# Moving attention scores ahead of a result's turn, and laying a final sum out by row tile

**Trace summary.** One profiled execution on the slowest core, in us unless ns is written; L12 is line 12 of the kernel. 1 busy time (PEld: TensorE's weight loads), 2 busy tenths in 40 slices (PEclk: granted clock), 3 DMA queues, 4 the chain that ended last, 5 costly groups with the idle time before them and its releaser, 6 DMA issues.

```text
span 895.8 us, 18258 instructions
## 1 busy us (share of the span) xinstructions
PE 763.2 (85%) x5083; PEld 629.3 (70%) x5083; DVE 578.2 (65%) x1663; ACT 478.4 (53%) x1311; POOL 358.6 (40%) x593
## 2 busy tenths in 40 slices
PE   4878999998999997789999999999678999999900
PEld 2435666666988994458888888888567888888700
DVE  4945555537996556835555775875569778888722
ACT  5455333356676655566666666665154666666500
POOL 0210000001884333411211444774887436666741
PEclk9979999998999999868999999998769999999955
DMA  7100000000230008998000000000001367777655
GB/s 221 25 27 1 0 0 0 0 1 15 79 87 6 0 0 253 360 359 265 2 1 1 3 1 20 26 18 20 30 25 51 128 210 273 268 269 272 228 180 158
DMA packets 64663, 86.94 MB, mean 97 GB/s; under 512 B 8833, under 2 KB 51358, under 8 KB 64351
## 3 DMA queue, kind: packets, MB, share of 16 engines
q1 hardware_dynamic: 59263, 75.46, 25.8%
q0 software_dynamic: 5344, 10.80, 3.8%
HBM read 24.66 MB, written 37.19 MB: 69 GB/s over the span
## 4 chain that ended last, share of the span: by engine, by line
PE 50%; DVE 15%; issue 11%; POOL 10%; ACT 8%; DMA 3%; SPq 2%; DVEq 0%; ACTq 0%; POOLq 0%
POOL rows_by_expert L781 5%; PE ps L1041 5%; PE ps3a L1082 3%; PE ps3b L1095 2%; POOL rows_by_token L811 2%; PE ps3b L991 2%; PE ps3a L991 2%; PE ps L981 2%; PE ps3a L981 2%; DVE hT L664 2%; DVE arena L1777 2%; PE ps L903 1%; PE ps3b L925 1%; DMA xrow<-rows_by_expert 1%; PE ps3a L932 1%
## 5 line engine op out<-in xcount | busy, mean ns | idle before, releaser
L811 POOL DMA_INDIRECT rows_by_token<-yrow,homei x93 | 90.9, 978 | 61.7 <-DVE yrow L1906 34.3
L1377 ACT CAST h_hi<-h_f 128x384 fp32r<-128x384 f32 x86 | 44.1, 513 | 73.9 <-DVE h_f L1888 63.7
L1326 ACT ACTIVATE arena<-ps3a,arena 128x141 f32<-128x141 f32 x192 | 55.5, 388 | 24.8 <-DVE arena L1777 24.7
L1777 DVE TENSOR_REDUCE arena<-ps3a 128x2 f32<-128x282 f32 x96 | 38.9, 446 | 45.1 <-PE ps3a L1082 45.1
L692 POOL TENSOR_TENSOR mg_low<-tvc,mg_high 128x256 fp32r<-128x256 f32 x64 | 46.2, 740 | 44.1 <-DVE mg_high L1519 44.1
L1041 PEld LDWEIGHTS ps<-arena 128*128 128x128 f32 x512 | 60.1, 193 | 0.0
L1041 PE MATMUL ps<-arena 128*128 128x17 f32 x512 | 59.7, 259 | 0.0
L1911 DVE TENSOR_TENSOR h_lo<-h_f,h_hi 128x384 fp32r<-128x384 f32 x86 | 48.8, 567 | 14.1 <-ACT h_hi L1377 12.4
L685 POOL COPY arena<-xn 128x141 f32 (+1 forms) x32 | 9.7, 306 | 119.4 <-PE ps3b L926 100.7
L1305 ACT ACTIVATE arena<-ps,vec,cst 128x141 f32<-128x141 f32 x32 | 15.1, 470 | 64.6 <-PE ps L1062 58.8
L745 POOL COPY arena<-arena 128x104 f32<-128x104 f32 x32 | 8.7, 271 | 90.9 <-ACT arena L1328 90.9
(11 more groups left out here) (430 smaller groups left out, 2717.3 us busy)
## 6 DMA issues: line engine op xcount, KB each, us to landing
rows_by_expert<-zeros SPq DMA_DIRECT2D x1, 18915.0 KB, 58.7
wb<-wparts SPq DMA_DIRECT2D x31, 512.0 KB, 2.9
wb<-wparts SPq DMA_DIRECT2D x31, 256.0 KB
xrow<-rows_by_expert SPq DMA_DIRECT2D x31, 195.0 KB
rows_by_token<-zeros SPq DMA_DIRECT2D x2, 2304.0 KB, 44.0
ysum<-rows_by_token SPq DMA_DIRECT2D x24, 192.0 KB, 4.2
tvc<-in_L_ffn_tv_W_dram SPq DMA_DIRECT2D x32, 128.0 KB
arena<-in_x_dram SPq DMA_DIRECT2D x2, 1024.0 KB, 7.6
```

The costliest lines, as they stand in the source:

```text
L811: pool.indirect_dma_start(yt[:, :], bass.IndirectOffsetOnAxis(ap=homei[:, q, s:s + 1], axis=0), yrow[:, q, s, :], None, oob_is_err=True).t ...
L1326: ins = act.activation(b_e[:, q, h, :], bank[2 + i][:, (h % 2) * N:(h % 2) * N + N], ACT.Exp, bias=b_nm[:, q, h:h + 1])
L1377: act.copy(h_hi[:, s, 0:n], h_f[:, s, 0:n]).then_inc(S("h_hi"), 1)
L1777: dve.tensor_reduce(b_nm[:, q, 2 * i:2 * i + n], bank[2 + i][:, 0:n * N].rearrange("p (h n) -> p h n", h=n), AX, ALU.max, negate=True).the ...
```

**Starting point.**

| | us |
|---|---|
| median of 3 runs | 917.64 |
| lowest, highest | 895.86, 925.29 |
| profiled execution, its own time | 897.67 |
| its span, first to last instruction | 895.8 |
| PE busy in the span | 763.2 (85%) |
| DVE, ACT, POOL busy | 578.2, 478.4, 358.6 |
| second attention, from the first scores to the last exponential | about 395 to 625 |
| shared expert, then routed experts, on PE | about 652 to 713, 713 to 849 |
| final sum, from the first load's issue to the end | 861.8 to 895.8 |

**Reference program.**

```python
h = tokenise(x)                                   # 32 x 64 x 128
h = concatenate([h, txt], axis=1)                 # 32 samples of 64 + 77 = 141 rows of 128
h = h + attention0(layernorm(h))
h = h + ffn0(layernorm(h))                        # weights merged for each sample by a gate
h = h + attention1(layernorm(h))                  # 8 heads of 16
h = h + moe(layernorm(h))                         # 8 experts, best 2 of each row, and a shared one
```

```python
h = silu(einsum('td,edh->eth', xt, w1)) * einsum('td,edh->eth', xt, w3)
y = einsum('eth,ehd->etd', h, w2)
out = einsum('te,etd->td', comb, y) + shared      # comb holds p at the two chosen experts
```

**Patch.** It has two parts. In `attn1_step`, PE takes the scores directly after q, k and v, before it waits for the norms; the kept rows' matmuls go from the step's start to behind that wait, with columns and a semaphore (`b_hm_done`) of their own. ACT's result goes into the middle of the exponentials (before the fifth), and DVE's addition of the kept rows from before the reduces to behind them, where it also waits for ACT's result. In the final sum ysum is laid out by tile, and 8 parts (`PARTS`: 5, 5, 5, 5, 4, 5, 3 and 4 tiles, two a group) take the place of the 12 chunks: 16 loads by SP; 8 stores of whole tiles, issued by ACT; 32 stores of tails, issued by SP. POOL adds the pairs of parts 1, 4 and 7, DVE the others.

```diff
+KEPT_AT = 280
+RANKS_AT = 416
+PARTS = []
+for _g in range(NG):
+    _a, _b = SPLIT[_g], SPLIT[_g + 1]
+    _m = (_a + _b + 1) // 2
+    PARTS += [(_a + _g, _m - _a, _a, None), (_m + _g, _b - _m + 1, _m, _g)]
...
-        ysum = sb("ysum", [P, NSH, 2, MS, D])
+        ysum = sb("ysum", [P, 2, XT, D])
...
@@ SP
-            for c in range(NSH):
+            for c, (i0, n, u0, g) in enumerate(PARTS):
                 for k in range(2):
-                    sp.dma_start(ysum[:, c, k], y[k, :, MS * c:MS * c + MS]).then_inc(S(f"y_in{c}"), 16)
...
-            for c in range(NSH):
-                sp.wait_ge(S("o_done"), c + 1)
-                for at, n, u, g in runs(c):
-                    if u is not None:
-                        sp.dma_start(out[u:u + n, 0:P].rearrange("u p d -> p u d"), ysum[:, c, 1, at:at + n]).then_inc(S("stored"), 16)
...
+                    sp.dma_start(ysum[:, k, i0:i0 + n], y[k, :, i0:i0 + n]).then_inc(S(f"y_in{c}"), 16)
+            for c, (i0, n, u0, g) in enumerate(PARTS):
+                if g is not None:
+                    sp.wait_ge(S("o_done"), c + 1)
+                    for v in range(SPLIT[g], SPLIT[g + 1]):
+                        a = NTAIL * (v - SPLIT[g])
+                        sp.dma_start(out[v, P:N], ysum[a:a + NTAIL, 1, i0 + n - 1]).then_inc(S("tails_stored"), 16)
+            sp.wait_ge(S("tails_stored"), 16 * B)
@@ POOL
-            for c in range(0, NSH, 2):
-                pool.wait_ge(S(f"y_in{c}"), 32)
+            for c, (i0, n, u0, g) in enumerate(PARTS):
+                if c % 3 == 1:
+                    pool.wait_ge(S(f"y_in{c}"), 32)
...
@@ PE, attn1_step
-                if live(t, 4, B) or live(t, 5, B) or ranked:
+                if live(t, 4, B) or ranked:
                     at_least(pe, S("b_o_ready"), min(t - 4, B))
+                    at_least(pe, S("b_h"), min(t - 5, B))
...
-                if live(t, 5, B):
-                    u = t - 5
-                    o = bank[1][:, 2 * OA:2 * OA + P + E]
-                    pe.matmul(o, hT[:, u * N:u * N + P], idg[:, :], start=fresh, stop=False, skip_group_check=True)
-                    mm = pe.matmul(o, b_o[:, u % 2, 0:P], wpg[:, :], start=False, stop=True, skip_group_check=True)
...
-                if live(t, 4, B):
-                    pe.wait_ge(S("b_on_ready"), t - 3)
-                    at_least(pe, S("b_h"), t - 4)
...
-                if live(t, 4, B):
-                    pe.transpose(bank[1][:, 0:P], b_on[:, r, :], ident)
-                    pe.matmul(bank[1][:, P:N], b_ot[0:HT, r, :], C("dsel", HT), start=True, stop=True, skip_group_check=True).then_inc(S("b_ot_done"), 1)
                 if live(t, 1, B):
                     pe.wait_ge(S("b_qk_ready"), t)
                     for h in (0, 2, 1, 3, 4, 6, 5, 7):
...
+                if live(t, 4, B) or live(t, 5, B):
+                    pe.wait_ge(S("b_on_ready"), min(t - 3, B))
+                    at_least(pe, S("b_o_ready"), t - 4)
+                    at_least(pe, S("b_h"), t - 5)
...
+                for g in ended:
+                    kept_tails(g)
+                if live(t, 5, B):
+                    u = t - 5
+                    o = bank[1][:, KEPT_AT:KEPT_AT + P + E]
+                    pe.matmul(o, hT[:, u * N:u * N + P], idg[:, :], start=True, stop=False, skip_group_check=True)
+                    pe.matmul(o, b_o[:, u % 2, 0:P], wpg[:, :], start=False, stop=True, skip_group_check=True).then_inc(S("b_hm_done"), 1)
+                if live(t, 4, B):
+                    pe.transpose(bank[1][:, 0:P], b_on[:, r, :], ident)
+                    pe.matmul(bank[1][:, P:N], b_ot[0:HT, r, :], C("dsel", HT), start=True, stop=True, skip_group_check=True).then_inc(S("b_ot_done"), 1)
@@ ACT
-                if live(t, 4, B):
+                def result():
                     u = t - 4
                     act.wait_ge(S("b_ot_done"), u + 1)
-                    at_least(act, S("b_a_done"), u)
+                    reuse(act, S("b_hm_done"), u, 2)
...
+                        if h == 4 and live(t, 4, B):
+                            result()
...
+                if live(t, 4, B) and not live(t, 1, B):
+                    result()
...
+            for c, (i0, n, u0, g) in enumerate(PARTS):
+                act.wait_ge(S("o_done"), c + 1)
+                m = n if g is None else n - 1
+                act.dma_start(out[u0:u0 + m, 0:P].rearrange("u p d -> p u d"), ysum[:, 1, i0:i0 + m]).then_inc(S("stored"), 16)
@@ DVE, behind the reduces
                 if live(t, 5, B):
                     u = t - 5
+                    if u == 0:
+                        dve.wait_ge(S("htail_set"), 1)
+                    dve.wait_ge(S("b_hm_done"), u + 1)
+                    at_least(dve, S("b_o_ready"), min(t - 3, B))
+                    dve.tensor_tensor(by_sample(hT)[:, u, 0:P + E], bank[1][:, KEPT_AT:KEPT_AT + P + E], hbias[:, :], ALU.add).then_inc(S("b_h"), 1)
```

More of the change, by code:

```diff
@@ L1043, in attn1_step @@
                     pe.matmul(ot, b_tl[:, r, 0:HT], v, start=False, stop=False, skip_group_check=True)
-                    mm = pe.matmul(ot, b_tl[0:HT, r, HT + P:2 * HT + P], vt, start=False, stop=True, skip_group_check=True)
-                    fresh = False
-                if live(t, 4, B) or live(t, 5, B):
-                    mm.then_inc(S("b_a_done"), 1)
+                    pe.matmul(ot, b_tl[0:HT, r, HT + P:2 * HT + P], vt, start=False, stop=True, skip_group_check=True).then_inc(S("b_a_done"), 1)
                 if live(t, 0, B) or live(t, 3, B):
@@ L1063, in attn1_step @@
                     mm.then_inc(S("b_qkv_done"), 1)
-                if live(t, 4, B):
-                    pe.wait_ge(S("b_on_ready"), t - 3)
-                    at_least(pe, S("b_h"), t - 4)
-                    at_least(pe, S("ranks_in"), sum(SPLIT[g + 1] + 11 <= t for g in range(NG)))
-                elif ended:
-                    pe.wait_ge(S("b_h"), t - 4)
-                for g in ended:
-                    kept_tails(g)
-                if live(t, 4, B):
-                    pe.transpose(bank[1][:, 0:P], b_on[:, r, :], ident)
-                    pe.matmul(bank[1][:, P:N], b_ot[0:HT, r, :], C("dsel", HT), start=True, stop=True, skip_group_check=True).then_inc(S("b_ot_done"), 1)
                 if live(t, 1, B):
@@ L1088, in attn1_step @@
                             mm.then_inc(S("b_s_done"), 1)
+                if live(t, 4, B) or live(t, 5, B):
+                    pe.wait_ge(S("b_on_ready"), min(t - 3, B))
+                    at_least(pe, S("b_o_ready"), t - 4)
+                    at_least(pe, S("b_h"), t - 5)
+                    at_least(pe, S("ranks_in"), sum(SPLIT[g + 1] + 11 <= t for g in range(NG)))
+                for g in ended:
[8 more added lines that the diff above has]
+                    pe.matmul(bank[1][:, P:N], b_ot[0:HT, r, :], C("dsel", HT), start=True, stop=True, skip_group_check=True).then_inc(S("b_ot_done"), 1)
                 if live(t, 2, B):
@@ L1758, in attn1_step @@
                                              C("vmask", HT).rearrange("p (h d) -> p h d", h=H), ALU.mult, ALU.mult).then_inc(S("b_on_ready"), 1)
[L1759 to L1763 removed]
                 for g in range(NG):
                     if SPLIT[g + 1] + 11 == t:
[L1766 removed]
+                        take_ranks(g, 1, RANKS_AT)
                         work[g] = place(g)
@@ L1915, in _ @@
             moe_steps(dve, moe_dve)
-            for c in range(NSH):
-                if c % 2 == 0:
-                    dve.wait_ge(S("y_pair"), c // 2 + 1)
+            odd = 0
+            for c, (i0, n, u0, g) in enumerate(PARTS):
+                if c % 3 == 1:
+                    dve.wait_ge(S("y_pair"), c // 3 + 1)
                 else:
+                    odd += 1
                     dve.wait_ge(S(f"y_in{c}"), 32)
-                    dve.tensor_tensor(ysum[:, c, 1], ysum[:, c, 0], ysum[:, c, 1], ALU.add).then_inc(S("y_odd"), 1)
-                    dve.wait_ge(S("y_odd"), c // 2 + 1)
-                for at, n, u, g in runs(c):
-                    m = P if u is not None else tail_rows(g)
-                    add = ht_t[0:m, g:g + 1, 0:D] if u is None else kept(u, n)
-                    ins = dve.tensor_tensor(ysum[0:m, c, 1, at:at + n], add, ysum[0:m, c, 1, at:at + n], ALU.add)
+                    dve.tensor_tensor(ysum[:, 1, i0:i0 + n], ysum[:, 0, i0:i0 + n], ysum[:, 1, i0:i0 + n], ALU.add).then_inc(S("y_odd"), 1)
+                    dve.wait_ge(S("y_odd"), odd)
+                m = n if g is None else n - 1
+                ins = dve.tensor_tensor(ysum[:, 1, i0:i0 + m], kept(u0, m), ysum[:, 1, i0:i0 + m], ALU.add)
+                if g is not None:
+                    ins = dve.tensor_tensor(ysum[0:tail_rows(g), 1, i0 + m], ht_t[0:tail_rows(g), g, 0:D], ysum[0:tail_rows(g), 1, i0 + m], ALU.add)
                 ins.then_inc(S("o_done"), 1)
```

25 lines of the change are left out of this document (6 added, 19 removed).

**Effect.** The kernel now needs 2.4% less time.

On one chip the change ran in 876.7 us (median of 4 runs, 875.7 to 878.4), the kernel before in 911.2 us (4 runs, 895.9 to 925.3). The ratio is 0.976, 95% interval [0.972, 0.979]: faster. It is not 876.7 / 911.2, since it compares only executions that no lower clock has lengthened. The first changed step begins at 410.5 us in both, so all 21.2 us lie behind it: the final sum starts 12.95 us earlier (848.82 for 861.77) and takes 8.3 us less (25.7 for 34.1 us from its first issue to the span's end).

What follows compares the result with a forecast made beforehand. TensorE, idling on VectorE's norms, bounded attention; DMA engines, then SyncE's issuing, bounded the final sum. From 897.67 us, 12 for attention and 9 for the final sum left 876.7, so 877 us; the forecast's own range was 870 to 882.

Steps and rivals of the forecast that it cites:

- Plain steps: Second attention: 15 steps with neither routing work, group end nor ranks fall from 7.15 to 6.6 us, 8.3 us gained.
- Steps with routing work: Second attention: 7 steps where VectorE has routing work between the reduces take about 7.0 us, 1.0 us gained.
- Group ends: Second attention: 3 steps that end a group, 8.47 us before, gain 0.8 us each, 2.4 us together.
- GpSimd, 0.3 lost: Second attention: scores wait for GpSimd's masked tail, wanted earlier; 0.3 us lost, between 0.1 and 1.4.
- The cover behind step 32: Attention steps after 32: GpSimd's scatters hide the kept rows' new wait, which would cost 2.3 us without that cover.
- The routed stage "stays": Routed experts after attention: what is gained before step 32 passes whole to this stage, whose own length stays.
- Final sum, 9 us gained: Final sum: 11.6 us gained at best, less 2.5 allowed for loads put off by ScalarE's stores; 9 us counted.
- The 20 us: Whole kernel: median lies 20 us above the profiled execution, place unknown, so the change's median may lie that much above forecast.
- A: Attention: the loop through the engines gives the gain back, step stays near 7.1 us; 889 us, chance 0.12.
- B: Final sum: shared DMA engines hold its gain to 5 us or less; 882 us, chance 0.12.
- C: Attention: steps at TensorE's floor, 3 us more, and less time at half clock, 4 more; 870 us, chance 0.10.
- D: Attention: new waits for ScalarE's result and VectorE's addition make steps longer than before; 902 us at 7.65 a step, chance 0.05.

Runs made afterwards that it cites:

- experiment 5: The change with ScalarE's result before the third exponential instead of the fifth: plain step 6.45 us, median 893.3 us, lowest execution 877.2 us.
- 6: The change with ScalarE's result before all exponentials: plain step 6.45 us, median 922.2 us, lowest execution 878.6 us.
- experiment 7: The change with ScalarE's result behind all exponentials: a step 7.99 us, attention stage 249.1 us, lowest execution 934.7 us.
- 8: The change with the kept rows' matmuls and VectorE's addition left in their old places: plain step 6.60 us, stage 189.3 us, lowest execution 869.6 us.
- 10: The change with kept rows' matmuls and VectorE's addition in their old places and ScalarE's result before the third exponential: median 881.2 us, ratio 0.963.
- Experiment 9: The change with GpSimd's masked tail ahead of its scatters: step 28 at 7.00 us, step 29 at 8.14; median 878.2 us, ratio 0.974.
- experiment 1: The change's attention part alone, with the final sum of the kernel before: attention stage 190.3 us, final sum 34.0 us, ratio 0.974.
- 4: The change with half of each group's tail stores issued by ScalarE: final sum ended at +26.3 us, median 875.1 us, ratio 0.958.
- experiment 2: The change's final sum alone, with the attention of the kernel before: attention stage 206.6 us, final sum 25.3 us, ratio 0.980.
- 11: The change with kept rows and addition in old places, result before the third exponential, tails issued from both queues: median 867.7 us, ratio 0.964.
- 12: The change with kept rows and addition in old places, result before third exponential, tails from both queues, masked tail before scatters: median 896.5 us, ratio 0.989.
- experiment 3: The change with the 8 whole-tile stores issued by SyncE too, so one queue: final sum 30.2 us, lowest execution 909.3 us.

**Why the prediction was right, step by step.**

**Plain steps, 6.6 us: right** (6.56), and by the loop that was given: experiments 5 to 7 move the one thing on which it hangs, and the step goes to 6.45 and 7.99.

**Steps with routing work, 7.0: too long.** They took 6.56 to 6.90 us. I let three of VectorE's small instructions fall between the reduces and put off the addition by 0.6 us; the rows show 0.34 at most. The seven gained 3.0 us where 1.0 was counted, the one term of the attention's sum that was mis-sized by more than it came to. **Group ends, 0.8 gained: 1.06** (8.47 to 7.41); experiments 8 and 10 show that 0.3 to 0.4 more was there, lost to the kept rows' new place.

**GpSimd, 0.3 lost: mis-sized.** TensorE's one wait for the masked tail is 0.93 us, in step 28, and that step is 0.35 longer than before where, for its ranks, 0.3 less was counted: 0.65 together, inside the bounds of 0.1 to 1.4. Experiment 9 shows the cause, and that taking it away gains nothing there, since VectorE is late next.

All steps 5 to 31 gained 13.1 us, 12 predicted. By term: plain steps 7.9 (8.3 counted), routing 3.0 (1.0), group ends 2.0 (2.4), steps ahead of the ranks with GpSimd's wait 0.2 (0.3). The near hit of the total is in part luck: the routing steps' surplus of 2.0 stands against half clock, which took about 1.3 us of step 20 and 1.5 of step 30 in the change (beside experiment 1), and about 0.9 of each of steps 14 and 31 before (beside their neighbours).

**The cover behind step 32: the total was right, the reason wrong.** I said GpSimd's scatters hide the kept rows in steps 33 to 37. TensorE is 13.9 us ahead at step 32 (603.27 for 617.16) and 13.4 at its first row of the shared experts (638.48 for 651.90), so about 0.5 us did go there, of the 2.3 that they would cost without cover. Then TensorE has its own 60 us of the shared experts, and before waited only 0.83 us at their end for the load; that wait is gone, which gives 14.3. GpSimd is now not what the routed stage's start hangs on: its load is issued 5.3 us ahead of TensorE's use.

**The routed stage "stays": all but one load.** At each of its first 30 tiles TensorE is 13.8 to 14.6 us ahead of before, at the last 12.9. Between them it waits for one block of weights, whose load took 5.03 us (the chain of waits, then the timeline):

```profile
823.35 5.03 DMA wb<-wparts
```

```profile
828.51 0.41 PE L1121 MATMUL ps3a<-h_hi,wb 128*128 128x384 f32 x1 [1.20 <-DMA wb<-wparts]
```

The last gap between tiles is 5.29 us here and 4.19 before; over the twelve experiments it is 4.9 to 5.3 in four (1, 4, 6, 7) and 4.0 to 4.3 in eight. The long gap is in five of the eight traces with the kept rows moved and in none of the six with them in their old place (before, 2, 8, 10, 11, 12). So it may be something that the change brings, about 1 us where it happens; nothing was run to settle it, and why the load is late stays open.

**Final sum, 9 us gained: 8.3, and the number is better than the reasons.** Against the best end, 11.6 gained, 3.3 us were lost. I took 2.5 for loads put off by ScalarE's stores. The rows divide the 3.3 otherwise: 1.4 for dearer issues (loads 8.09 us for 7.68; tails 0.45 us each where I took 0.42, from six tails issued alone), 1.4 for SyncE's waits for the first two groups' sums (0.74 and 0.66, for which I took nothing), and 0.5 at the end, where I let SyncE's last landing close the kernel and it was GpSimd's DRAIN. The last load landed 16.5 us after the first issue, 16.0 before, 15.4 in experiment 3 with one queue and as long a row of load issues as experiments 11 and 12 (8.2 us), where it landed at 16.5: the stores put it off by about 1 us, an estimate from these rows. That these three add up to nearly the allowance made for something else is luck. The sign that named three or four runs of tails with waits between was wrong too: there is one short wait among the 32.

The rule that I cited, the Trainium skill's "DMA: Bandwidth & Descriptors", section "Issuing engines are not separate DMA queues", holds in that the 16 engines are one limit for both queues: experiment 4, with issuing shared out, ends at share 0.98 to 1.12 and brings the last issue forward by 2 us only. But "only the issue time" is what was to be gained: experiment 3 puts it at 4.5 us.

**The 20 us** between the profiled execution and the median, of which I said that nothing in one trace shows them, lie ahead of 410 us by all the traces there are: from TensorE's mark of step 4 to the end the change's trace has 464.1 us and experiment 5's, 76 us longer in all, 462.2. No execution near the median of the kernel before was itself traced. The last section has more.

**Rivals.** A fell: the step is not near 7.1. B fell: 8.3 us, not 4. C's floor is real, 6.45 us, but needs the result one place earlier; its gain from the clock did not come in the change's trace (0.98 in both), but did in experiment 1's, 1.00 in steps 4 to 31 and 2.5 us less, so it is a matter of the execution. D's mechanism works as described in experiment 7, from one other place of the same instruction.

**What to carry over.**

When one engine waits for a result at a fixed point of every step, work that does not need the result can be put between, but the loop then runs through other engines: count it hop by hop, and try the neighbouring places of the one instruction on which it hangs (here 6.45, 6.56 or 7.99 us a step). Move only what fills the wait: the kept rows' move brought nothing. Where a queue's issuing bounds a stage, a second queue helps until another path is the longest; before splitting further, look at which engine closes last. Here that was GpSimd, 7.7 us behind an addition that VectorE might have made; that was not tried.

**What the hardware showed.**

**A stage that ran at half clock in some executions.** One stretch ahead of the changes, the same code in all kernels, in the traces of after and of experiment 1:

```profile
44.00:280.00 236.00, 221.99 (x1200) 154.98 (x1199) 147.88 (x415) 122.25 (x322) 60.26 (x101) 0.96 0.07 20
```

```profile
44.00:280.00 236.00, 229.69 (x720) 135.27 (x720) 78.82 (x282) 65.55 (x244) 12.84 (x35) 0.55 0.01 3
```

The clock there was 0.96 in before as well, 0.90 in experiment 2, 0.76 in 9. At a granted clock of 0.55, nearly all of it at 1.2 GHz, TensorE got through 720 instructions where at 0.96 it got through 1200, though it was busy 230 of 236 us. The second attention then began at 491.1 us and not at 410.5, 80 us later, which is more than any change here is worth. The kernels differ in nothing up to there, so totals of single executions could not be compared; lengths of stages could. What sets the clock in that stage was not looked into.

**An issue has a price of its own on the queue.** A DMA of 13 rows of 512 bytes held its issuing engine 0.45 us in the mean ((15.09 - 0.66) / 32): 0.41 for most, 0.5 to 0.9 for six of them from 863.2 to 867.0 us, while the DMA share was 1.08 to 1.15. A load of 192 to 320 KB took 0.51 (8.09 / 16), both on SyncE; a tail on ScalarE 0.49 in experiment 4.

**GpSimd closes late.** In all fourteen traces GpSimd's closing DRAIN ends 7.7 us after the end of its last addition, whether that addition is of three tiles or of four and whatever the other engines do; VectorE's DRAIN, 0.65 to 1.08 us long, is over 0.05 us after VectorE's last addition. Where the other engines are done sooner, this is the kernel's end: in experiment 4 ScalarE closes at 870.86 us, and for 1.7 us nothing runs until GpSimd's DRAIN ends at 872.52.
